# The attention output product of a batch in four parts at four steps

### What is the reference?

```python
B, S, D, H, HD = 8, 100, 256, 16, 128       # the context has 1444 rows per batch
def attention(inputs_q, inputs_kv, Wq, Wk, Wv, Wo):
    q = (inputs_q @ Wq).reshape(b, sq, H, HD) * (1.0 / np.sqrt(HD))
    k = (inputs_kv @ Wk).reshape(b, skv, H, HD)
    v = (inputs_kv @ Wv).reshape(b, skv, H, HD)
    attn = softmax(einsum('bqhd,bkhd->bhqk', q, k), axis=-1)
    ctx = einsum('bhqk,bkhd->bqhd', attn, v).reshape(b, sq, H * HD)
    return ctx @ Wo
x = x + tanh(g_xattn[0]) * attention(layernorm(x), ctx_2048, Wq, Wk, Wv, Wo)
x = x + tanh(g_ffn[0]) * experts(layernorm(x))   # 64 experts, top 6, and a shared one
```

### Which lines change?

The output product of a batch is cut into four parts (heads 0 to 4, 5 to 6, 7 to 11, 12 to 15) at steps 9, 11, 15 and 16 of the batch's own count (22, 24, 28 and 29 for the second batch of a pair; 28 and 29 are steps 2 and 3 of the next pair). Each part starts its sum in `yps` anew; VectorE scales each and adds it to the residual rows (`x1_pair`) at the end of its step, so there are four such additions to a batch where there was one. Counts on `s_yfree` and `s_yfull` go by parts. New waits on TensorE keep a part and the previous batch's routing, which use the same bank, apart. The output product of the last batch stays as it was, in the steps after the last tile.

```diff
 Y_STEP = {16: 0, 29: 1}
+Y_PARTS = ((9, 0, 5, 1), (11, 5, 7, 2), (15, 7, 12, 4), (16, 12, H, 5))
+Y_AT = {TILES * _j + _at: (_j, _p) for _j in range(2) for _p, (_at, _, _, _) in enumerate(Y_PARTS)}
+YP = len(Y_PARTS)
+Y_LAST = YP * (B - 1) + 2
...
@@ VectorE
-                        if a in Y_STEP:
-                            j = Y_STEP[a]
-                            dve.wait_ge(s_yfull, 2 * (i + at) + j + 1)
+                        if (a in Y_AT and not (last and at == 0 and Y_AT[a][0] == 1)) or (s >= STEPS and a in Y_STEP):
+                            j, part = Y_AT[a] if s < STEPS else (1, 0)
+                            dve.wait_ge(s_yfull, (2 * (i + at) + j) * YP + part + 1)
                             dve.wait_ge(s_xin[j], 16 * (i + at + 1))
                             nc.vector.scalar_tensor_tensor(out=x1_pair[0:S, j], in0=yps[0:S, 0:D], scalar=gates[0:S, 2:3], in1=x1_pair[0:S, j],
                                                            op0=ALU.mult, op1=ALU.add).then_inc(s_yfree, 1)
...
@@ TensorE
+                def output_part(i, j, part):
+
+                    _, h0, h1, g = Y_PARTS[part]
+                    b = 2 * i + j
+                    pe.wait_ge(s_accfree, (b * NG + g + 1) * DC + 1)
+                    pe.wait_ge(s_yfree, b * YP + part + 1)
+                    if part in (0, 2) and not (isinstance(b, int) and b == 0):
+                        if part == 0:
+                            pe.wait_ge(s_ex, b)
+                        else:
+                            pe.wait_ge(s_route, (b - 1) * BATCH_LINKS + links_before(11))
+                    heads_out(i, j, h0, h1).then_inc(s_yfull, 1)
...
                     for at, a in events_at(s, first):
-                        if a in Y_STEP:
...
+                        if s < STEPS and a in Y_AT and not (last and at == 0 and Y_AT[a][0] == 1):
+                            output_part(i + at, *Y_AT[a])
...
                         for j, stage_no in routing_at(a, s >= STEPS):
+                            if stage_no == 9 and not (last and at == 0):
+                                pe.wait_ge(s_yfree, (2 * (i + at) + j + 1) * YP + 3)
                             route(2 * (i + at) + j, stage_no, j)
```

More of the change, by code:

```diff
@@ L148 @@
 Y_STEP = {16: 0, 29: 1}
+Y_PARTS = ((9, 0, 5, 1), (11, 5, 7, 2), (15, 7, 12, 4), (16, 12, H, 5))
+Y_AT = {TILES * _j + _at: (_j, _p) for _j in range(2) for _p, (_at, _, _, _) in enumerate(Y_PARTS)}
+YP = len(Y_PARTS)
+Y_LAST = YP * (B - 1) + 2
+assert all(h1 * S <= (256 * (g + 1) if g < NG - 1 else Q) for _, _, h1, g in Y_PARTS)
 Y_EARLY = 10
@@ L520, in _ @@
             sp.dma_start(xnt[:, :, 0:(B - 1) * S], xnt_cols[:, :, 0:(B - 1) * S]).then_inc(s_xnt, 16)
-            sp.wait_ge(s_yfree, B + 1)
+            sp.wait_ge(s_yfree, Y_LAST)
             def expert_weights(e, k, fresh):
@@ L799, in pair @@
                             j = Y_STEP[a - 1]
-                            sc.wait_ge(s_yfree, 2 * (i + at) + j + 2)
+                            sc.wait_ge(s_yfree, Y_LAST if s >= STEPS else (2 * (i + at) + j + 1) * YP + 1)
                             sc.dma_start(x1_rows[bass.ds(2 * (i + at) + j, 1)].rearrange("o s d -> (o s) d"), x1_pair[0:S, j]).then_inc(s_yst[j], 16)
@@ L959, in route @@
                         dve.wait_ge(s_const, 7)
-                    after(s_yfree, b + 2)
+                    after(s_yfree, Y_LAST if isinstance(b, int) and b == B - 1 else (b + 1) * YP + 1)
                     link(nc.vector.bn_stats(stats[0:S, 0], x1_pair[0:S, j]))
@@ L1362, in weighted_sum, with heads_out @@
                                 ins.then_inc(s_accfull, 1)
-                def heads_out(i, j, h0, h1):
+                def heads_out(i, j, h0, h1, first=True, last=True):
                     return products(yps[0:S, 0:D], [(ut_hi[:, c, h * S:(h + 1) * S], ut_lo[:, c, h * S:(h + 1) * S],
                                                      n_hi[:, h, c, :], n_lo[:, h, c, :]) for h in range(h0, h1) for c in range(DC)],
-                                    first=h0 == 0, last=h1 == H)
+                                    first=first, last=last)
+                def output_part(i, j, part):
[9 more added lines that the diff above has]
+                    heads_out(i, j, h0, h1).then_inc(s_yfull, 1)
                 for s in range(ALL_STEPS if last else STEPS):
@@ L1374, in pair @@
                         pe.wait_ge(s_accfree, i * 2 * NG * DC + (NG + 4) * DC + 1)
-                        pe.wait_ge(s_yfree, 2 * i + 2)
+                        pe.wait_ge(s_yfree, (2 * i + 1) * YP + 1)
                         pe.wait_ge(s_route, 2 * i * BATCH_LINKS + links_before(11))
-                        heads_out(i, 1, 0, Y_EARLY)
+                        heads_out(i, 1, 0, Y_EARLY, last=False)
                     if s < STEPS:
@@ L1408, in pair @@
                     for at, a in events_at(s, first):
-                        if a in Y_STEP:
[L1411 to L1420, removed]
+                        if s < STEPS and a in Y_AT and not (last and at == 0 and Y_AT[a][0] == 1):
+                            output_part(i + at, *Y_AT[a])
+                        elif s >= STEPS and a in Y_STEP:
+                            pe.wait_ge(s_accfree, i * 2 * NG * DC + (2 * NG - 1) * DC + 1)
+                            heads_out(i, 1, Y_EARLY, Y_EARLY + 2, first=False, last=False)
+                            pe.wait_ge(s_accfree, (i + 1) * 2 * NG * DC + 1)
+                            heads_out(i, 1, Y_EARLY + 2, H, first=False).then_inc(s_yfull, 1)
                         for j, stage_no in routing_at(a, s >= STEPS):
+                            if stage_no == 9 and not (last and at == 0):
+                                pe.wait_ge(s_yfree, (2 * (i + at) + j + 1) * YP + 3)
                             route(2 * (i + at) + j, stage_no, j)
```

### What did one profiled run look like?

The page is one execution under the profiler, slowest core; times in us unless marked ns, Lnnn a source line. Parts: engine busy times, 40 slices in busy tenths (PEclk is TensorE's granted clock), DMA queues, the critical chain, the costliest instruction groups (busy, mean ns, idle before and its releaser), DMA issues.

```text
span 1393.3 us, 44412 instructions
## 1 busy us (share of the span) xinstructions
PE 1258.4 (90%) x17040; PEld 951.7 (68%) x17040; DVE 981.1 (70%) x2468; ACT 653.2 (47%) x1652; POOL 763.7 (55%) x638
## 2 busy tenths in 40 slices
PE   7699999999998999899899989988998899999991
PEld 6467768876776887676678767765877666666660
DVE  5377776777688688667876875887776566676661
ACT  4345543544344355334444542444343357777770
POOL 3444564645455655355565635456334447788883
PEclk9989999999999999999999999999999999999995
DMA  6266611101101111010121101112000659999984
GB/s 189 79 206 175 195 49 31 36 25 36 28 19 44 46 42 38 9 43 24 32 57 38 32 22 40 28 25 64 17 26 19 173 123 225 231 229 223 219 184 91
DMA packets 115317, 118.81 MB, mean 85 GB/s; under 512 B 27949, under 2 KB 105125, under 8 KB 115125
## 3 DMA queue, kind: packets, MB, share of 16 engines
q1 hardware_dynamic: 98549, 98.65, 25.7%
q0 software_dynamic: 15696, 16.74, 7.2%
q10 hardware_dynamic: 880, 0.82, 0.2%
HBM read 83.35 MB, written 32.77 MB: 83 GB/s over the span
## 4 chain that ended last, share of the span: by engine, by line
PE 43%; DVE 27%; issue 11%; DMA 5%; POOL 5%; ACT 4%; SPq 4%; DVEq 1%; POOLq 0%; ACTq 0%
PE ps L1245 26%; PE ps L1343 11%; DVE ps L1022 6%; PE ps L1504 4%; DVE pt L1081 3%; ACT probs L784 2%; DVE neg_max L1037 2%; POOL pt_lo L622 2%; DMA moe_sum<-eo,xe 2%; DVE ps L1064 2%; DVE ut_lo L1073 2%; DVE row_inv L1053 2%; SPq L464 2%; PE ps L1477 1%; DMA raw<-in_ctx_rows 1%
## 5 line engine op out<-in xcount | busy, mean ns | idle before, releaser
L622 POOL TENSOR_TENSOR pt_lo<-pt,pt_hi 128x1536 bf16<-128x1536 f32 (+1 forms) x104 | 311.4, 2994 | 345.3 <-ACT pt_hi L764 345.3
L1245 PE MATMUL ps<-pt_hi,c_hi 128*128 128x256 f16 (+1 forms) x1152 | 323.0, 280 | 40.0 <-DVE ut_lo L1073 39.9
L1245 PE MATMUL ps<-pt_hi,c_lo 128*128 128x256 f16 (+1 forms) x1152 | 322.4, 280 | 0.0
L1245 PE MATMUL ps<-pt_lo,c_hi 128*128 128x256 bf16 (+1 forms) x1152 | 322.3, 280 | 0.0
L784 ACT ACTIVATE probs<-ps,neg_max 128x361 f32<-128x361 f32 x400 | 219.5, 562 | 217.6 <-DVE neg_max L1037 217.6
L1343 PE MATMUL ps<-ct_hi,q_hi 128*32 128x361 f16 x3200 | 264.1, 319 | 16.2 <-ACT probs L784 12.0
L1081 DVE STREAM_TRANSPOSE pt<-probs 128x1536 f32<-128x1536 f32 (+1 forms) x104 | 176.8, 1700 | 123.0 <-POOL pt_lo L622 68.8
L1343 PE MATMUL ps<-ct_lo,q_hi 128*32 128x361 bf16 x3200 | 263.0, 318 | 0.0
L1343 PE MATMUL ps<-ct_hi,q_lo 128*32 128x361 f16 x3200 | 262.9, 318 | 0.0
L764 ACT ACTIVATE pt_hi<-pt 128x1536 f16<-128x1536 f32 (+1 forms) x104 | 148.7, 1430 | 182.8 <-DVE pt L1081 182.8
L707 POOL DMA_INDIRECT moe_sum<-eo,xe x128 | 196.5, 1535 | 61.9 <-issue 33.8
(11 more groups left out here) (173 smaller groups left out, 2494.1 us busy)
## 6 DMA issues: line engine op xcount, KB each, us to landing
wgu<-in_egu_t SPq DMA_DIRECT2D x64, 352.0 KB
xn_rows<-row SPq DMA_DIRECT2D x16, 752.3 KB, 7.0
raw<-in_ctx_rows SPq DMA_DIRECT2D x376, 32.0 KB, 1.7
raw<-in_ctx_cols SPq DMA_DIRECT2D x64, 180.5 KB, 2.3
xe<-xn_rows SPq DMA_DIRECT2D x64, 150.6 KB
wd<-in_ed_t SPq DMA_DIRECT2D x64, 88.0 KB
wd<-in_ed_t SPq DMA_DIRECT2D x64, 64.0 KB
n_hi<-in_wv_t SPq DMA_DIRECT2D x2, 1024.0 KB, 8.2
```

The source lines that it names most:

```text
L622: nc.gpsimd.tensor_tensor(pt_lo[g % 2][:, :, off:off + m], pt[:, :, 0:m], pt_hi[g % 2][:, :, off:off + m], ALU.subtract).then_inc(s_plo, 1)
L1245: ins = nc.tensor.matmul(dst, l, r, start=first and n == 0, stop=last and n == len(steps) - 1)
```

### How long did it take before?

| what | before |
|---|---|
| median of three runs | 1401.15 us (1399.74 to 1402.55) |
| the profiled execution's own time | 1394.9 us |
| its span in the profile | 1393.3 us |
| mean granted TensorE clock | 0.974 |
| TensorE busy | 1258.4 us, 90% |
| VectorE busy | 981.1 us, 70% |
| ScalarE busy | 653.2 us, 47% |
| GpSimd busy | 763.7 us, 55% |

### What was predicted before the run?

It took TensorE, nearly unbroken in the attention, as the bound. Gains near 5.7 us per pair less 1.4 gave net 4.3, over 3.5 pairs 15 us, of which 13 were taken: 1388 us, between 1375 and 1401.

### Did it help?

Run time went down by 1.5%.

The kernel takes 1376.28 us (median of 6 executions, 1372.89 to 1378.53) where the kernel before takes 1399.26 us (6, 1392.56 to 1402.55); the ratio is 0.9845, with a 95% interval of 0.9817 to 0.9873. That is 1.55% faster, 23.0 us by the medians and 21.7 us by the ratio, inside the range, and well over the 13 us that were forecast.

A forecast was written before the change was run, and what follows sets the result against it.

The forecast's parts named there:

- the part between two batches: Part at step 15, between a batch's sixth group and next batch's first weighted sum: nearly all of 2.20 us wait gone.
- the wait for `q_lo`: TensorE's 3.04 us wait behind an early part: the pause lets VectorE catch up with routing, counted as 2 us per pair.
- the exponentials: TensorE's 1.51 us wait in the other batch, behind an early part: counted as 1 us won per pair.
- The loss behind the shortened block: Next wait behind the last part returns from 0.78 us to the usual 1.5: 0.7 us more per batch, 1.4 per pair.
- the prediction's first sentence: In the attention TensorE works nearly without a break, so the end moves by its idle time, from late `ut_lo` or exponentials.
- The strongest way to the other side: VectorE waits at four steps; 28 new TensorE waits of 0.7 us cost 20 against 15: 1406 us; slower had chance 0.11.

### Why was the prediction right, and where it fell short?

The direction and the range were right, and the main mechanism too. The kernel is faster because pieces of the 10.57 us output product now stand where TensorE waited (it idles 15.1 us less in the attention), and because with fewer long waits TensorE's clock falls to half, 1.2 instead of 2.4 GHz, less often (10.2 instead of 17.1 us, which costs 3.4 us less). The forecast priced the first and not the second.

**The sum, from the traces.** In the two profiles the last output product ends 20.2 us earlier. From 85 us, behind the start-up, to that end TensorE was idle 67.0 us before and 51.9 us after, and at half clock for 17.1 and 10.2 us; half of the time at half clock is lost, so 15.1 + 3.4 = 18.5 us. The other 1.7 us are no work of the change: one and the same matmul ahead of the first part starts at 102.35 us before and at 100.67 after. For three variants, each against the kernel before, idle time and half clock give 7.3, 0.6 and 14.4 us and the start-up 0.2, 1.2 and 1.5, where the product ended 8.4, 3.0 and 16.1 us earlier. (The variants: 12 of the 16 heads issued ahead of the waiting weighted sum, with one addition as before; the change with its two early parts put back into the part of step 15; the change with the part of step 15 put back into step 16.)

**Waits that a part stands in front of.** The forecast gave the part between two batches 2.2 us, and 0.5 us for the pair's other batch, nearly all of the wait gone. All of it went: waits of 2.20, 1.97, 1.88, 0.56, 0.55 and 0.34 us, 7.5 us in all where 9.5 were counted. With the product left as one sum and one addition, but 12 of its 16 heads issued ahead of that weighted sum, the kernel before gained 7.1 us (ratio 0.9949) at an unchanged mean clock of 0.969; so here the place on TensorE is what counts, and the further sums and additions of the parts are not needed. For the wait for `q_lo`, the low half of the query tiles, 2 us a pair were counted, 7 in all, and 1.39 came in each of three pairs (3.04 to 1.65 in one), 4.2 in all, near the 1.3 us of the part that stands in front of it. For the exponentials 1 us a pair was counted: 0.8 us came in two pairs, in a third the wait grew by 0.8, and in the first pair it fell by 2.1 (2.36 to 0.25), which is not shown to be the parts' doing, as it was 0.57 us in the kernel with the 12 heads moved, where nothing changed ahead of it. The loss behind the shortened block was put at 0.7 us a batch, 4.9 in all; it was up to 1.5 (0.71 before; 0.61 and 1.60 after) and 5.9 in all. So the terms that the forecast named come to 8.7 us with the first pair's wait, 6.6 without it, and not to 15.

Not counted was the weighted sum of step 11, whose wait fell by 1.1 to 1.25 us in three pairs (2.41 to 1.16 us in one), 3.6 in all. Nor was a wait in the last batch's product, 1.98 us before and 0.35 after; but that product starts 75.9 and 76.0 us behind the end of the one before it, so its wait only made room for a stretch at half clock. All waits between 180 and 1100 us went from 68.8 to 55.4 us, 13.3 less. That this is the 13 us that were forecast from them is luck: terms that were too large and terms that were left out cancel.

**The step that failed** is the prediction's first sentence: "the end moves by what it idles there". It moves by the idle time and by the clock behind it. In the kernel before, every stretch at half clock between 85 us and the last output product started at the end of a wait of 1.97 to 3.05 us or up to 1.3 us behind it, and cost up to 1.67 us; the change took the waits of 1.9 us and more from 18 to 9. Over the timed executions the mean clock rose from 0.969 to 0.977, and within the executions of one and the same kernel 0.001 of clock went with about 1 us of time (57 executions of five kernels pooled; four of them singly 0.4 to 1.4 us, the six of the kernel after none), so 0.008 of clock are, as an estimate, 6 to 8 us, and about 15 us remain for the waits. That the clock is a cause and no mere companion was tried: with useless matmuls in its waits, which filled idle time and shortened nothing else, the kernel before got about 3 us faster (1396.2 beside 1399.9 us, ratio 0.9979, 0.9961 to 0.9996), clock 0.975 against 0.971. It also fits that the early parts are worth more than their waits: with them put back the kernel took 1394.1 us instead of 1376.3, though its profile had only 7.7 us more idle time; it had 30.7 us at half clock instead of 10.2.

The Trainium skill, "TensorE: Matmul & The Clock Gate", Part 1: The HAM clock gate, says that TensorE's clock has two levels and that a monitor chooses by how busy the engine has been lately. The traces agree: matmuls of 256 columns follow each other at 0.11 us at full clock or at 0.21 us at half, and nothing between lasts. "Perfetto Trace Analysis" in the same skill, section Matmul Optimizations, says that "it's important that matmuls execute back-to-back in batches"; here an engine that is 90% busy gained from it.

**The strongest way to the other side** was that VectorE, waiting for each part, would bring a new wait of 0.7 us at each of 28 parts. It did not: no wait of TensorE is put down to an addition, VectorE's standing ahead of the additions fell from 42.8 to 10.1 us, and the added additions cost VectorE 9.5 us (13.4 against 3.9) while TensorE computed the next scores. VectorE's busy time rose by 19.0 us in all, as some of its unchanged small operations ran longer as well: the 48 additions that make `row_sum` took 18.7 us, 11.6 before. The fall in VectorE's standing is not the cause of the gain either: the kernel with 12 heads moved and the one without early parts, in which VectorE stood 21.9 and 40.9 us, took 1394.5 and 1394.1 us.

**What stays open.** Not every wait of 2 us is followed by half clock (the one of 2.41 us at 676.62 us before was, the one of 2.40 us at 419.73 us was not), and the mean clock differs between executions of one kernel (0.965 to 0.974 in the kernel before); so the split between waits and clock, about 15 and 6 to 8 us, is an estimate. Moving the first part to step 10 took away the waits for `q_lo` and in step 11 in the trace, and TensorE idled 42.7 us there instead of 51.9; a single execution at a lower clock (0.968) took 1377.4 us, so what the move is worth in time is not known.

### What carries over to other kernels?

A long piece of independent work on the busiest engine is best laid where that engine waits: look for the waits one by one in its timeline and put a piece of the right length between the producer's last work and the instruction that waits. Price a wait of TensorE at more than its length where the granted clock falls behind such waits: look at the windows of 5 us just behind them. When single executions scatter by half a per cent, look at the mean granted clock of each before reading a difference from the times.

### What did the hardware show that was not expected?

The granted clock of an engine that was busy 90% of the time fell to half (1.2 GHz) behind a wait of only 2.27 us, for about 3.3 us (384.2 to 387.5 us in the kernel before).

Four tiny copies of VectorE (32 partitions by 8 elements) took 4.21 us in one place after the change, beside GpSimd's subtraction of the probabilities; before, in the same step, GpSimd was issuing a DMA when they began, and they took 1.09 us. Timelines of VectorE and GpSimd after, then of VectorE before:

```profile
594.21 4.21 DVE L1058 COPY row_inv<-row_sum 32x8 f32<-32x8 f32 x4
```

```profile
593.90 3.09 POOL L627 TENSOR_TENSOR pt_lo<-pt,pt_hi 128x1536 bf16<-128x1536 f32 x1
```

```profile
598.64 1.09 DVE L1053 COPY row_inv<-row_sum 32x8 f32<-32x8 f32 x4
```

The Trainium skill, "SBUF — State Buffer", SBUF: two separate sides, says that GpSimd and VectorE share a port pair as an exclusive lock: a GpSimd instruction, or one of VectorE's that uses both of its port pairs, as fp32 copies within SBUF do, has it for the whole instruction if it started first. The rows agree: the copies began 0.3 us behind the start of GpSimd's 3.09 us and ended 1.4 us behind its end. Nothing was run to test it.
